# Linear attention per head as (query features times key features) times values, with pair heads interleaved, and bias rows opened in one 128-row pass

**Profile.** How to read it: one execution, slowest core, us unless ns; L and a number is a source line. 1 busy time by engine, 2 the same in 40 slices (tenths; PEclk the granted TensorE clock), 3 DMA queues, 4 the chain that set the end, 5 groups by cost and what they waited for, 6 DMA issues and landing times.

```text
span 197.6 us, 3142 instructions
## 1 busy us (share of the span) xinstructions
PE 187.9 (95%) x1113; PEld 168.4 (85%) x1113; DVE 159.4 (81%) x326; ACT 136.1 (69%) x239; POOL 14.0 (7%) x28
## 2 busy tenths in 40 slices
PE   6499999999999999999999999999999999999963
PEld 6357678888879999899897999999999999989751
DVE  1499879697867979999899999978797679988332
ACT  3152337999999925889999989694985388762320
POOL 1699000000000000000000000000000000000010
PEclk9999999999999999999999999999999999999998
DMA  5999999997779899999797869993889896900002
GB/s 190 388 410 356 399 407 397 334 368 243 236 243 363 289 400 372 341 351 371 290 329 304 278 231 354 326 359 95 289 273 408 271 307 212 408 13 0 0 3 80
DMA packets 18793, 55.75 MB, mean 282 GB/s; under 512 B 1445, under 2 KB 2213, under 8 KB 18778
## 3 DMA queue, kind: packets, MB, share of 16 engines
q1 hardware_dynamic: 18346, 55.32, 77.7%
q10 hardware_dynamic: 432, 0.23, 0.5%
HBM read 55.16 MB, written 0.39 MB: 281 GB/s over the span
## 4 chain that ended last, share of the span: by engine, by line
issue 86%; POOL 6%; DMA 2%; PE 2%; DVE 1%; ACT 0%; ACTq 0%; POOLq 0%
POOL scratch L299 6%; DMA ends<-in_dst_dram 2%; PE acc L791 1%; PE small L786 1%; POOLq L96 0%; POOL scratch L295 0%; DVE yt L595 0%; POOL rstd L297 0%; PE wk L611 0%; DVE hf L447 0%; ACT et L424 0%; ACTq L315 0%; ACTq L314 0%; ACT f_hid L427 0%; POOL endf L292 0%
## 5 line engine op out<-in xcount | busy, mean ns | idle before, releaser
L473 DVE TENSOR_TENSOR w_lo<-raw,w_hi 128x768 fp32r<-128x768 f32 x98 | 89.1, 951 | 5.4 <-ACT w_hi L312 5.3
L312 ACT CAST w_hi<-raw 128x768 fp32r<-128x768 f32 x98 | 78.9, 840 | 15.1 <-DMA raw<-in_w_dram 10.7
L675 PE MATMUL acc<-raw,xT 128*128 128x384 f32 x88 | 31.1, 491 | 0.2 <-ACT xT L322 0.2
L675 PE MATMUL acc<-w_hi,xT_hi 128*128 128x384 f32 x88 | 26.0, 376 | 0.0
L675 PE MATMUL acc<-w_hi,hid_hi 128*128 128x384 f32 x96 | 25.8, 349 | 0.0
L675 PE MATMUL acc<-w_lo,hid_hi 128*128 128x384 f32 x96 | 24.4, 335 | 0.0
L675 PE MATMUL acc<-w_hi,hid_lo 128*128 128x384 f32 x96 | 24.4, 335 | 0.0
L675 PEld LDWEIGHTS acc<-raw,xT 128*128 128x128 f32 x88 | 15.8, 190 | 9.2 <-issue 0.8
L675 PE MATMUL acc<-w_hi,xT_lo 128*128 128x384 f32 x88 | 22.5, 336 | 0.0
L675 PE MATMUL acc<-w_lo,xT_hi 128*128 128x384 f32 x88 | 22.4, 335 | 0.0
L503 DVE CUSTOM_DVE_ANT_0 qk<-h,vecs 128x768 f32<-128x768 f32 x18 | 17.1, 951 | 0.8 <-ACT h L333 0.8
(11 more groups left out here) (106 smaller groups left out, 245.5 us busy)
## 6 DMA issues: line engine op xcount, KB each, us to landing
raw<-in_w_dram SPq DMA_DIRECT2D x31, 1152.0 KB, 7.3
vecs<-in_vectors_dram SPq DMA_DIRECT2D x9, 768.0 KB, 5.2
raw<-in_qkv_dram SPq DMA_DIRECT2D x6, 1152.0 KB, 7.3
raw<-in_proj_dram SPq DMA_DIRECT2D x2, 1152.0 KB, 6.0
raw<-in_w_dram SPq DMA_DIRECT2D x3, 384.0 KB, 4.7
out_dram<-yt SPq DMA_DIRECT2D x2, 192.0 KB, 1.9
x_sb<-in_x_dram SPq DMA_DIRECT2D x1, 192.0 KB, 3.4
x_sb<-in_x_dram ACTq DMA_DIRECT2D x1, 192.0 KB, 3.6
```

Source lines behind the costliest of these rows:

```text
L312: nc.scalar.copy(w_hi[:, n % PARTS, :], raw_of(s)).then_inc(hi_done, 1)
L473: nc.vector.tensor_tensor(w_lo[:, n % PARTS, :], raw_of(s), w_hi[:, n % PARTS, :].bitcast(F32), ALU.subtract).then_inc(lo_done, 1)
L675: last = nc.tensor.matmul(bank[:, a, 0:HALF], left, right[:, a * HALF:(a + 1) * HALF], start=opens and k == 0, stop=closes and k == len(pa ...
```

**Starting point.**

| what | before |
|---|---|
| measured time, median of 3 runs | 200.78 us (199.47 to 200.79) |
| the profiled execution's own time | 199.17 us |
| its span | 197.6 us |
| TensorE matmul busy (share of the span) | 187.9 us (95%) |
| VectorE busy | 159.4 us (81%) |
| ScalarE busy | 136.1 us (69%) |
| DMA | 55.75 MB, mean 282 GB/s |
| granted TensorE clock | 0.995 of full speed |

**Task.**

```python
xn = _layernorm(x)
qkv = xn @ qkv_w.T + qkv_b                       # 12 heads of 64
q_p = relu(ratio * q @ proj_mat.T) + EPS         # 256 features
k_p = relu(ratio * k @ proj_mat.T) + EPS
kv = jnp.einsum('blhm,blhd->bhmd', k_p, v)
k_sum = k_p.sum(axis=1)
num = jnp.einsum('blhm,bhmd->blhd', q_p, kv)
den = jnp.einsum('blhm,bhm->blh', q_p, k_sum)
out = num / den[..., None]
mix = out.reshape(B, L, DIM) @ proj_w.T + proj_b
x = x + gnn(xn) + mix                            # gnn ends with + b2
x = x + ffn(_layernorm(x))
```

**Modification.**

- Features: q and k of a pair lie side by side in one tile `qkT`, so one matmul of 256 columns makes the query and key features of a head for half of the 256 feature rows. Four such matmuls replace two of 256 and four of 128 columns, and the two heads alternate.
- Products: key features times query features, a 128x128 matrix per head, replace key features times values (four matmuls of 128 columns for four of 65); then this matrix times the values gives numerator and denominator (two matmuls of 65 columns for four).
- Bias rows: the rounded rows and their remainders lie in one 128-partition tile (remainders from partition 32, zeros elsewhere), and a matmul of 128 rows picks both. Two matmuls replace four of 5 rows.
- Around it: GpSimd clears the row tile at the start, the rows are loaded twice, and ScalarE's copy of a turned q or k is two copies of half the columns.

```diff
             def keep_att(t):
-                nc.scalar.copy(kv[:, :, :].rearrange("p a d -> p (a d)"), small[:, 0:4 * (MD + 1)])
+                nc.scalar.copy(pair_att[:, :, :].rearrange("p a n -> p (a n)"), small[:, 0:2 * P])
...
-                        nc.scalar.copy(halves((qT, kT)[n].rearrange("p t n -> p (t n)")), blocks(wk)).then_inc(qkT_ready, 1)
+                        for a in range(2):
+                            last = nc.scalar.copy(qkT[:, 3 * a:3 * a + 3, n, :],
+                                                  wk[:, a, 0:HALF].rearrange("p (t n) -> p t n", t=3))
+                        last.then_inc(qkT_ready, 1)
...
+            nc.gpsimd.memset(row_sb[:, :], 0.0).then_inc(rows_clear, 1)
...
                     for a in range(2):
-                        for part in (row_hi, row_lo):
-                            nc.tensor.matmul(bank[:, a, 0:HALF], pick[:, rows_of[g], :],
-                                             part[:, a * HALF:(a + 1) * HALF], start=part is row_hi, stop=False)
+                        nc.tensor.matmul(bank[:, a, 0:HALF], pick[:, rows_of[g], :],
+                                         row_parts[:, a * HALF:(a + 1) * HALF], start=True, stop=False)
...
-                for h in range(2):
-                    rows_ = slice(h * MD, (h + 1) * MD)
-                    nc.tensor.matmul(wk[:, h, 0:MF], kT[rows_, t, :], pm_sb[rows_, :], start=True, stop=True)
-                    for m in range(2):
-                        last = nc.tensor.matmul(wk[:, h, MF + m * P:MF + (m + 1) * P], pm_sb[rows_, m * P:(m + 1) * P],
-                                                qT[rows_, t, :], start=True, stop=True)
+                for m in range(2):
+                    for h in range(2):
+                        rows_ = slice(h * MD, (h + 1) * MD)
+                        last = nc.tensor.matmul(wk[:, h, m * MF:(m + 1) * MF], pm_sb[rows_, m * P:(m + 1) * P],
+                                                qkT[rows_, t, :, :].rearrange("p a n -> p (a n)"), start=True, stop=True)
...
-                        at = (2 * h + m) * (MD + 1)
-                        last = nc.tensor.matmul(small[:, at:at + MD + 1], feats[:, h, m * P:(m + 1) * P],
-                                                v1[:, 2 * t + h, :], start=True, stop=True)
+                        q_at, k_at = m * MF, m * MF + P
+                        last = nc.tensor.matmul(small[:, h * P:(h + 1) * P], feats[:, h, k_at:k_at + P],
+                                                feats[:, h, q_at:q_at + P], start=(m == 0), stop=(m == 1))
...
                 for h in range(2):
-                    for m in range(2):
-                        last = nc.tensor.matmul(small[:, NUM0 + h * (MD + 1):NUM0 + (h + 1) * (MD + 1)],
-                                                feats[:, h, MF + m * P:MF + (m + 1) * P], kv[:, 2 * h + m, :],
-                                                start=(m == 0), stop=(m == 1))
+                    last = nc.tensor.matmul(small[:, NUM0 + h * (MD + 1):NUM0 + (h + 1) * (MD + 1)], pair_att[:, h, :],
+                                            v1[:, 2 * t + h, :], start=True, stop=True)
```

More of the change, by code:

```diff
@@ L79 @@
 PAIR_STARTS = (41, 53, 65, 71, 78, 92)
-PAIR_AT = dict(zip("pair_features features pair_kv keep_kv pair_num divide".split(), (0, 0, 3, 2, 5, 5)))
+PAIR_AT = dict(zip("pair_features features pair_products keep_att pair_num divide".split(), (0, 0, 3, 2, 5, 5)))
 AO_TURN, AO_HI, AO_LO = (PAIR_STARTS[-1] + k for k in (6, 7, 6))
@@ L134, in build_gps_layer @@
         attT = sb("attT", [P, P])
[L135 to L138, removed]
+        row_sb = sb("row_sb", [P, D])
+        row_parts = sb("row_parts", [P, D], F32R)
+        pick = sb("pick", [P, 4, P], F32R)
         pm_sb = sb("pm_sb", [P, MF])
@@ L146, in build_gps_layer @@
         endf = sb("endf", [P, 2, EC])
-        kv = sb("kv", [P, 4, MD + 1])
+        pair_att = sb("pair_att", [P, 2, P])
         alpha = sb("alpha", [P, 2])
@@ L163, in build_gps_layer @@
         hot = scratch[:, 0:2 * EC * P // 2].bitcast(BF16).rearrange("p (a c n) -> p a c n", a=2, c=EC)
-        qT = scratch[:, 0:D].rearrange("p (t n) -> p t n", t=TB)
-        kT = scratch[:, D:2 * D].rearrange("p (t n) -> p t n", t=TB)
+        qkT = scratch[:, 0:2 * D].rearrange("p (t a n) -> p t a n", t=TB, a=2)
         v1 = scratch[:, 2 * D:2 * D + MH * (MD + 1)].rearrange("p (h d) -> p h d", h=MH)
@@ L176, in build_gps_layer @@
         plane = ps("plane", [P, 512])
-        NUM0 = 4 * (MD + 1)
+        NUM0 = 2 * P
         def blocks(bank):
@@ L209, in build_gps_layer @@
         qkv_ready, qkT_psum, qkT_ready = sem("qkv_ready"), sem("qkT_psum"), sem("qkT_ready")
-        feat_psum, feat_ready, kv_psum, kv_ready = sem("feat_psum"), sem("feat_ready"), sem("kv_psum"), sem("kv_ready")
+        feat_psum, feat_ready = sem("feat_psum"), sem("feat_ready")
+        pair_att_psum, pair_att_ready = sem("pair_att_psum"), sem("pair_att_ready")
+        rows_clear, row_parts_ready = sem("rows_clear"), sem("row_parts_ready")
         num_psum, ao_ready, aoT_psum, aoT_hi_done, aoT_lo_done = sem("num_psum"), sem("ao_ready"), sem("aoT_psum"), sem("aoT_hi_done"), sem("aoT_lo_done")
@@ L214, in build_gps_layer @@
         dve_chain = sem("dve_chain")
-        SMALLS = 4
+        SMALLS = 5
+        ROWS, LOW = 5, 32
         def weight_view(u):
@@ L243, in _ @@
             sp.dma_start(x_sb[:, 0:HALF], x[:, 0:HALF]).then_inc(x_landed, 16)
-            smalls = [(b1_sb[:, :, :], b1),
-                      (row_sb[:, :], rows), (pm_sb[0:MD, :], pm), (pm_sb[MD:P, :], pm)]
+            smalls = [(b1_sb[:, :, :], b1), (pm_sb[0:MD, :], pm), (pm_sb[MD:P, :], pm),
+                      (row_sb[0:ROWS, :], rows), (row_sb[LOW:LOW + ROWS, :], rows)]
             ffn_arrays = [(w_in_sb[:, :, :], w_in), (b_in_sb[:, :], b_in), (w_out_sb[:, :], w_out)]
@@ L262, in _ @@
                 if u == SMALLS_AFTER:
+                    sp.wait_ge(rows_clear, 1)
                     for tile, where in smalls:
@@ L376, in hidden_hi, with keep_att @@
                 nc.scalar.copy(hid_hi[:, c * TB:(c + 1) * TB, :].rearrange("p t n -> p (t n)"), hf[:, :]).then_inc(hid_hi_done, 1)
[L378 to L382, removed]
+            def keep_att(t):
+                act.wait_ge(pair_att_psum, t + 1)
+                nc.scalar.copy(pair_att[:, :, :].rearrange("p a n -> p (a n)"), small[:, 0:2 * P]).then_inc(pair_att_ready, 1)
+            pair_stages = {"keep_att": keep_att}
             stages = {"take": take, "add_scores": add_scores, "exponent": exponent, "scale_att": scale_att, "add_b1": add_b1,
@@ L387, in _ @@
                     act.wait_ge(small_landed, 16 * SMALLS)
-                    nc.scalar.copy(row_hi[:, :], row_sb[:, :]).then_inc(row_hi_ready, 1)
+                    nc.scalar.copy(row_parts[:, :], row_sb[:, :]).then_inc(row_hi_ready, 1)
                 for name, c in stages_at(i):
@@ L490, in counts @@
                 for r in range(4):
-                    last = nc.vector.tensor_scalar(pick[:, r, :], ones[0:5, :], ident[0:5, r:r + 1], None, ALU.mult)
+                    last = nc.vector.tensor_scalar(pick[:, r, :], ones[:, :], ident[:, r:r + 1], ident[:, LOW + r:LOW + r + 1],
+                                                   ALU.mult, ALU.add)
                 link(last)
                 dve.wait_ge(row_hi_ready, 1)
-                link(nc.vector.tensor_tensor(row_lo[:, :], row_sb[:, :], row_hi[:, :].bitcast(F32), ALU.subtract))
-                nc.vector.tensor_scalar(pick[:, 3, :], pick[:, 3, :].bitcast(F32), ident[0:5, 4:5], None, ALU.add).then_inc(pick_ready, 1)
+                nc.vector.tensor_tensor(row_parts[LOW:2 * LOW, :], row_sb[LOW:2 * LOW, :],
+                                        row_parts[LOW:2 * LOW, :].bitcast(F32), ALU.subtract).then_inc(row_parts_ready, 1)
+                dve.wait_ge(row_parts_ready, 1)
+                nc.vector.tensor_scalar(pick[:, 3, :], pick[:, 3, :].bitcast(F32), ident[:, ROWS - 1:ROWS],
+                                        ident[:, LOW + ROWS - 1:LOW + ROWS], ALU.add, ALU.add).then_inc(pick_ready, 1)
                 dve.wait_ge(pick_ready, 1)
@@ L716, in pair_features, with pair_products @@
                 take_wk(feat_ready, t + 1)
-                for h in range(2):
-                    rows_ = slice(h * MD, (h + 1) * MD)
-                    nc.tensor.matmul(wk[:, h, 0:MF], kT[rows_, t, :], pm_sb[rows_, :], start=True, stop=True)
-                    for m in range(2):
-                        last = nc.tensor.matmul(wk[:, h, MF + m * P:MF + (m + 1) * P], pm_sb[rows_, m * P:(m + 1) * P],
-                                                qT[rows_, t, :], start=True, stop=True)
+                for m in range(2):
[3 more added lines that the diff above has]
+                                                qkT[rows_, t, :, :].rearrange("p a n -> p (a n)"), start=True, stop=True)
                 last.then_inc(feat_psum, 1)
-            def pair_kv(t):
```

(22 more changed lines are left out.)

**Forecast.** TensorE was taken as the bound from 10 to 177 us; three terms summed to 7.7 us, of which about 0.55 + 4.1 + 0.55, or 5.2 us, would arrive. Predicted: 195.6 us, between 192.8 and 199.0.

**Outcome.** New time over old: 0.960, so faster.

The changed kernel takes 192.0 us (median of 4 runs, 191.82 to 193.1) where the kernel before takes 200.22 us (4 runs). The ratio is 0.960, 95% interval 0.955 to 0.966, so 8.2 us less. Times here are medians of all runs, while ratios leave out the two executions, one of the kernel before and one in an experiment, that fell into a slower state.

What follows compares the result with a forecast made beforehand.

Steps and rivals of the forecast that it cites:

- the bound from 10 to 177 us: From 10 to 177 us TensorE is busy without a gap, so its saved time comes off until another engine takes over.
- bias openings: Around q, k, v and at the output projection: two matmuls save about 0.55 us, four times, 2.2 us.
- products with numerators: In the pairs: 128-column products cost the same, numerator records halve; 0.4 us less per pair, 2.4 us for six.
- features: In the pairs: alternating heads overlap most of the way, about 1.1 us instead of 1.62, 3.1 us for six.
- the discount: Counts a third of 1.65 us around q, k, v (ScalarE), three quarters of the pairs' 5.5 us (VectorE).

**Why the predicted gain was too small.**

The kernel went from 200.22 to 192.0 us, 8.2 us less, where 5.2 were forecast. The main cause of the gain: TensorE set the pace, the change took 8.6 us off its stream of matmuls (counted from start to start), and the profiled span became 7.5 us shorter. Of the 8.6, 3.4 are the features of the six pairs of heads, which now run on both halves of TensorE's rows at once for their whole length (1.06 us a pair instead of 1.62), 2.7 the numerators (0.36 us instead of 0.81) and 2.5 the bias openings (0.70 us with the two matmuls before instead of 1.33, at the output projection). No run changed the numerators alone, but the pairs' stretches bear them out: with only the order of the old feature matmuls changed they are 0.53 to 0.55 us shorter, and with the whole change five of six are a further 0.43 to 0.49 shorter.

- The prediction took TensorE for the bound from 10 to 177 us, and that was right. In five of six pairs the time between a pair's first record and the next mark fell by 0.96 to 1.02 us, which is what the pair's own matmuls had lost.
- The sum of its three terms (bias openings, products with numerators, features), 7.7 us, was a little low: 8.6 were measured. Products and numerators were put at 2.4 us together and gave 2.7. Products of 128 columns cost the same as those of 65, as forecast: 0.81 us for eight records, before and after.
- The bias openings were put at 0.55 us each and gave 0.63. The estimate counted from the first bias matmul and so left out the gap ahead of it: before the change the 5-row matmul starts 0.44 us after two matmuls that take 0.35, and the next one 0.28 us later where the pitch is 0.17. With 128 rows the gaps are gone: starts at 169.29, 169.64 and 169.99 us. The Trainium skill, "TensorEngine Tiling (Array Packing)", section "Key Properties", says that changing the tiling mode drains TensorE. The trace agrees with that as far as a gap at each change between 5 and 128 rows goes; no run here split the drain from the two matmuls saved.
- The features were put at 1.1 us a pair, because the two heads would overlap once they alternate, and came to 1.06. Size and overlap were right, and alternation alone is enough: with the old matmuls they took 1.08 us. It is not needed, though: with the merged matmuls in the order head after head the kernel took 192.43 us and the features 1.07 us. What these orders have in common is how early the second head's first matmul comes: behind three matmuls of the first head it started 0.55 us late, behind one or two at once. That this is the reason is inferred from the starts.
- The step that failed is the discount. Of the TensorE time saved, the prediction let only a third of the three openings near q, k and v count, because ScalarE was busy 24.0 of 25 us there and was to get longer copies, and three quarters of the pairs' gain, because VectorE would be busy 95%. With the bias change alone, the three stretches with those openings were 0.76, 0.62 and 0.66 us shorter, so ScalarE's busy share by itself kept none of it. The two copies that replace one took 0.84 us together instead of 0.80. With the whole change VectorE did reach 95% (78.91 of 83 us) and five of the six pairs still gave their full microsecond. A busy share below 100% was taken for a loss; what was lost are two waits of 0.48 us, both for an attention matrix that ScalarE scales at the end of the softmax. The discount took off 2.5 us where about 1 was lost.
- Both engines did hold TensorE once each. ScalarE did so near q, where the stretch from q to k became only 0.22 us shorter with the whole change: a weight load landed late, ScalarE stood 1.00 us for it, and its chain then met TensorE late. With the bias rows alone the same wait for the load was 0.38 us and TensorE lost nothing; with the change's features written head after head it was 1.93 us and TensorE lost 1.39. The forecast had no such wait for a load. The other wait is VectorE's share: it wrote weight remainders for 2.69 us ahead of its part of the softmax, ScalarE waited 0.89 us for it, and TensorE 0.48 for both, in one pair of six.
- With another 4.1 us taken off TensorE, by leaving one product of three out of 12 weight steps, a loss of the size that was forecast did appear: the kernel took 189.24 us, 2.8 us less instead of 4.1. VectorE was then busy 97%, and TensorE waited up to 1.26 us from start to start at a turned (transposed) attention matrix. Some places still gave everything (1.35 us of 1.38 behind the last pair's start), others next to nothing, so the slack ran out place by place.

**What to carry to other kernels.**

When one engine runs without a gap through a stretch, count what is taken from its stream in full, as five of the six pairs gave it here, up to where another engine's chain in fact arrives late. In this kernel a neighbour at 95% was a bound on the next change and hardly a tax on this one. To price a loss, follow the dependent chain (here the softmax, and the weight load ahead of it) to the point where the pacing engine meets it, and not the neighbour's busy share. Put matmuls on the two halves of the rows next to each other in the program: here they ran two at a time when one or two on the same half stood ahead, and not from the start when three did.

**What the runs showed of the hardware that was not expected.**

- A matmul on the other half of TensorE's rows is shown to start ahead of one that stands before it in the program. In the kernel before, the second head's first matmul (256 columns) starts at 151.10 us, and the first head's last one (128 columns), which stands before it, only at 151.31. With the merged matmuls written head after head, two records start together at 145.48 us. The Trainium skill, "TensorE: Matmul & The Clock Gate", section "The mechanism", says that matmuls start in program order and only weight loads are pulled ahead; the traces here differ from it, and do not show whether the engine or the compiler moved the matmul.
- The reach seemed short: behind one or two matmuls the overlap was complete (1.06 to 1.08 us), behind three the first 0.55 us went without. Longer runs on one half were not tried, and no run shows what sets this reach.
